# An fp32 causal convolution on TensorE: its band matrices stored turned, with the units innermost, and read from memory as the moving operand

## The chip, the core and the metric

The kernel runs on one core of a Trainium2 chip. The metric is the time of one execution on the device in microseconds. The core's engines are TensorE (PE; PEld in the profile is its loading of weights), VectorE (DVE), ScalarE (ACT), GpSimd (POOL) and SyncE (SP), which issues most of the DMAs. Each runs its own list of instructions in order; they wait for each other by semaphores.

## What is computed

A small audio tower over 2048 tokens (32 sequences of 64 tokens after folding four frames into one) of width 1024, all in float32. Three parts follow each other: a tokenizer with a dynamic convolution, an attention over each sequence, and a block of 16 small feed-forward heads. The change is in the first. Cut to it, the reference is:

```
h = xf @ W_proj + b_proj                       # xf: 32 x 64 x 1024
y = layernorm(h, ln_g, ln_b)
w = softmax((y @ W_wgen + b_wgen).reshape(B, 64, 8, 5))
yp = pad(y, 4 tokens in front)
taps = stack([yp[:, k:k + 64] for k in range(5)])
conv[b, t, head, :] = sum over k of taps[k, b, t, head, :] * w[b, t, head, k]
out = h + relu(conv @ W_ff + b_ff)
```

So for each sequence and head the convolution is a product with a 64 x 64 matrix that has five weights in each row, a band, and zeros elsewhere.

## The kernel before

The kernel is written by hand, engine by engine: there is no scheduler, and the order of each engine's instructions is that of the code. Tokens are treated in four chunks (CH) of 512 columns; a chunk holds eight sequences, two in each of four tiles (TILES) of 128 tokens. Activations lie with the 1024 features on the partitions, in eight blocks of 128; a block is a head of the convolution. One head and one tile make a *unit*, 32 units in a chunk.

Large products are made from two parts of each operand (high and low, in the type fp32r) by three matmuls, `split3` (lines 333 to 335); the small ones of the convolution take plain fp32.

**The bands.** At the end of a chunk's gates (`gates`, lines 1199 to 1230) VectorE has five weights for each token and unit in `wk5`, 128 tokens x 32 units x 5. SyncE writes them into a zeroed area of device memory, `band_s`, each token's row shifted by one place against the one before (`band_skew`, two DMAs). Read back in rows (`band_load`, four DMAs), the area gives the band matrices: `band0` for chunk 0, `band` for the others, 64 x 2 partitions with 16 matrices of 128 columns. In them the tokens of the output are on the partitions, but the matmul wants the tokens of the input there. So TensorE transposes them: in `turn(n, h)`, beside the four transposes of the head's activations (line 1571, into a bank of PSUM from which ScalarE copies to `yt`), it transposes two 128 x 128 pieces of the band (line 1581) into bank 1, and VectorE copies the result to `ar` (`band_evac`, line 1253). `conv(n, h)` then makes 16 matmuls of 64 x 64 x 64 (line 1600, each shown as two in the trace), with the activations `yt` as the weights and the band `ar` as the moving operand. They are laid on the four quarters of the array: two halves of rows by the sequence, two halves of columns by half a head. The result is evacuated twice: ScalarE writes the high part (`conv_high`, line 876), VectorE the low part (`conv_low`, line 1258).

**The order around it.** On TensorE the projections of all chunks come first (`a_step`). Chunk 0's convolution stands alone: `turn` of head h + 1, then `conv` of head h, eight times. The convolution of chunk c + 1 is interleaved with the third group (`A_GROUPS[2]`, two of the eight output blocks) of the feed-forward of chunk c: six matmuls of `split3`, `turn` of a head, `conv` of the head before, eight times (`b_step`). In chunk 0's feed-forward GpSimd splits the weights into high and low parts as they are loaded (line 327), after a wait for the last band transposes of chunk 0, because `band0` lies where the low parts go. On VectorE the copy of the first band of chunk 2 stands behind the gates of chunk 3. On SyncE `band_skew` and `band_load` stand in the same queue as the stores and loads of the stages.

Of the kernel before, what the change touches and what calls it, by code (L numbers as in the profile page):

```python
# [6 lines left out]
SEQ = FRAMES // STRIDE  # L7
# [21 lines left out]
ROW = P + TAPS - 1  # L29
BAND = SEQ * (ROW + 1) + SEQ  # L30


def audio_tower(nc, x_t, w_proj, w_ff, w_gen, w_qkv_t, w_o_t, up, down, vecs, perm, *outs):
# [9 lines left out]
    band_s = nc.dram_tensor("band_s", [CH, UNITS * BAND], F32, kind="Internal").ap()  # L43

    ctx = ExitStack()
    with ctx:
# [5 lines left out]
        def sem(name):  # L52
# [25 lines left out]
        wk5 = place("wk5", [P, UNITS, TAPS], F32, CONST + 6016)  # L78
# [20 lines left out]
        zero = place("zero", [P, UNITS * BAND // P], F32, R2 + 48 * KIB)  # L99
# [3 lines left out]
        band0 = place("band0", [P, UNITS // 2, P], F32, R2 + 48 * KIB)  # L103
# [9 lines left out]
        ar = place("ar", [P, 2, N // 2], F32, E + 8 * KIB)  # L113
        band = place("band", [P, UNITS // 2, P], F32, E + 16 * KIB)
# [72 lines left out]
        band_ld = [[sem(f"band_ld{n}{i}") for i in range(2)] for n in range(2)]  # L187
        yt_mm, at_mm, yt_ev, ar_ev = (
            sem(s) for s in ("yt_mm", "at_mm", "yt_ev", "ar_ev"))
# [264 lines left out]
        def _(sp):  # L454
# [57 lines left out]
            def band_skew(n):  # L512
                sp.wait_ge(sm5, n * 8 + 8)
                sp.wait_ge(band_zeroed, 16 * min(n + 2, CH))
                for s in range(2):
                    dst = band_s[n].rearrange("(u n) -> u n", u=UNITS)[:, s * SEQ:s * SEQ + SEQ * (ROW + 1)]
                    dst = dst.rearrange("u (q n) -> q u n", q=SEQ)[:, :, 0:TAPS]
                    sp.dma_start(dst, wk5[s * SEQ:(s + 1) * SEQ, :, :]).then_inc(skewed, 16)

            def band_load(n):  # L520

                sp.wait_ge(skewed, 32 * (n + 1))
                if n == 0:
                    sp.wait_ge(band_zeroed, 16 * CH)
                elif n == 1:
                    sp.wait_ge(a_mm, CH * KB)
                else:
                    sp.wait_ge(at_mm, n * KB)
                src = band_s[n].rearrange("(u n) -> u n", u=UNITS)[:, TAPS - 1:TAPS - 1 + SEQ * ROW]
                src = src.rearrange("(m a) (q n) -> a q m n", a=2, q=SEQ)[:, :, :, 0:P]  # L530
# [160 lines left out]
        def _(g):  # L691
# [36 lines left out]
            g.wait_ge(at_mm, 8)  # L728
# [416 lines left out]
        def _(v):  # L1145
# [54 lines left out]
            def gates(n):  # L1200

                since(v, lgt_mm, n, 1, 1)
                since(v, skewed, n - 1, 32, 32)
# [25 lines left out]
                v.tensor_tensor(wk5[:, :, :], wk5[:, :, :], su5[:, :].unsqueeze(2).to_broadcast(per),  # L1229
# [32 lines left out]
            for h in range(CONV_HEADS + 1):  # L1262
                if h < CONV_HEADS:
                    band_evac(0, h)
# [3 lines left out]
            def b_step(c):  # L1268
# [16 lines left out]
                for h in range(CONV_HEADS + 1):  # L1285
                    if h < CONV_HEADS:
                        band_evac(c + 1, h)
# [188 lines left out]
        def _(pe):  # L1476
# [82 lines left out]
            def turn(n, h):  # L1559
# [9 lines left out]
                y, b = db[n], band0 if n == 0 else band  # L1569
# [380 lines left out]
```

## Time and profile before

| | us |
|---|---|
| median of 3 runs | 996.25 (995.29 to 996.93) |
| the profiled execution, its own time | 1000.3 |
| its span, from the first to the last instruction | 997.8 |
| TensorE busy | 959.8 |
| VectorE / ScalarE / GpSimd busy | 507.4 / 426.6 / 401.4 |
| convolution of chunk 0 | about 215 to 232 |
| convolutions of chunks 1, 2, 3 | about 267 to 291, 329 to 359, 392 to 415 |

The profile of the one execution is read in several views. The page gives shares of the span. Groups by line say what a kind of instruction costs in all. The timeline gives the start of each piece of work and its length, and behind it in brackets how long the engine was idle and what ended that. Matmuls overlap, so the length of one (the time until its result is there) is longer than the step from its start to the next start; costs of TensorE are read from starts.

### The profile page before, as it was taken

The numbers are of one execution on the slowest core, as the hardware profiler recorded it, in microseconds if no ns is written. First come the engines' busy times: TensorE is split into PE (matmuls) and PEld (weight loads), VectorE is DVE, ScalarE is ACT, GpSimd is POOL, SyncE is SP. The second block draws the span as 40 slices with busy tenths as digits, with TensorE's granted clock in tenths as the row PEclk, the third lists the DMA queues.
The fourth block names the chain that finished last, engine by engine and source line by source line (L and its number), as shares of the span: only waits on it lengthen the run. The fifth ranks groups of instructions, "written<-read, shape, count | busy, mean of one in ns | idle before, by whom it ended". The sixth has DMA issues, their size and how long they took to land.

```text
span 997.8 us, 15717 instructions
## 1 busy us (share of the span) xinstructions
PE 959.8 (96%) x6108; PEld 713.8 (72%) x6108; DVE 507.4 (51%) x841; ACT 426.6 (43%) x756; POOL 401.4 (40%) x324
## 2 busy tenths in 40 slices
PE   7999999999999799999999999999999999999996
PEld 5777878777777688788778878878887877533331
DVE  6144444478545610454466256257154468759451
ACT  6144444464552542444444244234232232467553
POOL 1124242435651113535352352342023278668632
PEclk9899999999999999999999999999999999999999
DMA  8550908286345225418300300200024976724521
GB/s 287 199 203 1 184 34 176 61 151 170 127 138 153 92 43 162 139 64 302 120 11 12 106 2 21 106 1 22 29 81 157 265 264 235 272 92 127 175 79 63
DMA packets 74919, 122.87 MB, mean 123 GB/s; under 512 B 29143, under 2 KB 38359, under 8 KB 70878
## 3 DMA queue, kind: packets, MB, share of 16 engines
q1 hardware_dynamic: 68686, 104.93, 35.0%
q0 software_dynamic: 5120, 16.78, 4.9%
q8 instruction: 48, 0.79, 0.3%
q10 hardware_dynamic: 1040, 0.16, 0.1%
q14 instruction: 25, 0.20, 0.1%
HBM read 79.36 MB, written 42.50 MB: 122 GB/s over the span
## 4 chain that ended last, share of the span: by engine, by line
PE 79%; DVE 5%; POOL 5%; issue 4%; ACT 3%; DMA 2%; SPq 0%; POOLq 0%; ACTq 0%; DVEq 0%
PE bank L333 20%; PE bank L334 19%; PE bank L335 19%; PE bank L1848 6%; PE bank L1857 6%; POOL vacc L369 2%; DMA stage<-w_proj 2%; POOL wf_l L327 2%; DVE yr_l L1197 2%; PE bank L1600 2%; DVE sq L414 1%; ACT sq L419 1%; PE bank L1730 1%; PE bank L435 1%; ACT yr_h L857 1%
## 5 line engine op out<-in xcount | busy, mean ns | idle before, releaser
L369 POOL TENSOR_TENSOR vacc<-vacc,sq 128x512 f32<-128x512 f32 x72 | 96.8, 1344 | 41.6 <-ACT sq L419 28.3
L333 PE MATMUL bank<-xa_h,wp_h 128*128 128x512 f32 x256 | 104.1, 406 | 7.1 <-DVE xa_l L1148 7.1
L333 PE MATMUL bank<-cv_h,wf_h 128*128 128x512 f32 x256 | 104.9, 410 | 4.1 <-DVE lg L1212 2.4
L334 PE MATMUL bank<-xa_l,wp_h 128*128 128x512 f32 x256 | 101.8, 398 | 0.0
L335 PE MATMUL bank<-xa_h,wp_l 128*128 128x512 f32 x256 | 101.7, 397 | 0.0
L334 PE MATMUL bank<-cv_l,wf_h 128*128 128x512 f32 x256 | 100.5, 393 | 0.0
L335 PE MATMUL bank<-cv_h,wf_l 128*128 128x512 f32 x256 | 100.4, 392 | 0.0
L1129 ACT ACTIVATE gt<-bank 128x512 f32<-128x512 f32 x128 | 66.2, 602 | 54.1 <-PE bank L1848 54.0
L735 POOL TENSOR_TENSOR fo<-fo,res 128x512 f32<-128x512 f32 x32 | 42.3, 1337 | 112.6 <-ACT fo L881 69.6
L1848 PE MATMUL bank<-dd,up_f 64*128 64x512 f32 x256 | 64.9, 625 | 0.4 <-ACT gt L1129 0.4
L397 POOL TENSOR_TENSOR acc<-acc,ho 128x512 f32<-128x512 f32 x24 | 34.2, 1424 | 72.4 <-ACT ho L852 70.1
L333 PEld LDWEIGHTS bank<-xa_h,wp_h 128*128 128x128 f32 x256 | 49.3, 192 | 18.9 <-DVE xa_l L1148 7.1
L1857 PE MATMUL bank<-gt,dn_f 128*64 128x512 f32 x256 | 62.2, 608 | 0.0
L333 PEld LDWEIGHTS bank<-cv_h,wf_h 128*128 128x128 f32 x256 | 48.3, 189 | 17.2 <-issue 6.2
L419 ACT ACTIVATE sq<-sq 128x512 f32<-128x512 f32 x56 | 34.5, 637 | 53.3 <-DVE sq L414 53.3
L334 PEld LDWEIGHTS bank<-xa_l,wp_h 128*128 128x128 f32 x256 | 49.4, 193 | 10.9 <-issue 0.7
L800 POOL DMA_INDIRECT out<-hg,rows x32 | 36.8, 1151 | 50.5 <-DVE hg L1460 48.8
L335 PEld LDWEIGHTS bank<-xa_h,wp_l 128*128 128x128 f32 x256 | 49.3, 193 | 10.7
L1315 DVE TENSOR_SCALAR qk<-bank,vec 128x512 f32<-128x512 f32 x16 | 12.0, 750 | 87.2 <-PE bank L335 87.1
L335 PEld LDWEIGHTS bank<-cv_h,wf_l 128*128 128x128 f32 x256 | 48.3, 189 | 10.5
L334 PEld LDWEIGHTS bank<-cv_l,wf_h 128*128 128x128 f32 x256 | 48.4, 189 | 9.9 <-issue 0.9
L333 PE MATMUL bank<-xc_h,wq_h 128*128 128x512 f32 x128 | 53.5, 418 | 0.0
(178 smaller groups left out, 2173.7 us busy)
## 6 DMA issues: line engine op xcount, KB each, us to landing
xs<-x_t SPq DMA_DIRECT2D x32, 256.0 KB, 6.2
h_s<-ho SPq DMA_DIRECT2D x8, 1024.0 KB, 5.0
res<-h_s SPq DMA_DIRECT2D x32, 256.0 KB, 3.6
h_s<-fo SPq DMA_DIRECT2D x32, 256.0 KB, 2.4
dc<-h_s SPq DMA_DIRECT2D x4, 2048.0 KB, 8.9
h<-h_s SPq DMA_DIRECT2D x8, 1024.0 KB, 8.1
h_s<-h SPq DMA_DIRECT2D x8, 1024.0 KB, 5.3
band_s<-zero SPq DMA_DIRECT2D x4, 1072.0 KB, 8.5
```

What stands on the lines that cost most here:

```text
L327: e.tensor_tensor(l, st, h.bitcast(F32), ALU.subtract)\
L333: pe.matmul(o, wh, xh, start=start, stop=False)
L334: pe.matmul(o, wh, xl, start=False, stop=False)
L335: return pe.matmul(o, wl, xh, start=False, stop=stop)
L369: g.tensor_tensor(vacc[:, :], t[:, 0, :] if k == 1 else vacc[:, :], t[:, at, :], ALU.add).then_inc(ln_vac, 1)
L397: g.tensor_tensor(acc[:, :], blk(0) if k == 1 else acc[:, :], blk(k), ALU.add).then_inc(ln_sum, 1)
L419: act.activation(d, d, ACT.Square).then_inc(ln_sq, 1)
L735: g.tensor_tensor(fo[m % 4][:, :], fo[m % 4][:, :], res[:, m % 2, :], ALU.add).then_inc(ff_add, 1)
L800: g.indirect_dma_start(out=outs[c], out_offset=bass.IndirectOffsetOnAxis(ap=rows[:, k:k + 1], axis=0), in_=hg[c % 3][:, k, :], in_offset=N ...
L1129: act.activation(gt[a % 2][:, i, :], bank[i][:, :], ACT.Gelu).then_inc(gelu_ok, 1)
L1848: mm = pe.matmul(bank[2 * blk + j][:, :], up_f[r, a, cols], dd[r, a, :], start=True, stop=True)
L1857: pe.matmul(bank[4 + a % 2][side, :], dn_f[:, FFB * a + 2 * head + blk, :], gt[a % 2][:, i, :], start=blk == 0, stop=blk == 1).then_inc(g_ ...
```

## The change

The band area gets another layout. For each of the two sequences of a tile there are 68 lines of 64 places of 32 floats: line = token of the input (four of padding in front), place = token of the output, and the 32 units innermost. A weight of tap k of output token q goes to line q + k, place q. Read back in lines, the band has the input tokens on the partitions, as the matmul wants them, so the transposes into bank 1, the copies to `ar` and their semaphores are gone, and `conv` reads `band[:, :, h * TILES + t]`, 64 floats that lie 32 floats apart.

`wk5` is laid out tap by tap. `band_skew` is ten DMAs of 64 x 32 floats in place of two of 64 x 32 x 5; `band_load` is two DMAs of 64 x 2048 floats in place of four of 64 x 8 x 128. The waits that told that the band had been transposed (`at_mm`) now tell that it has been used (`cv_mm`).

```
-BAND = SEQ * (ROW + 1) + SEQ
+LINE = SEQ * UNITS
+SEQ_ROWS = SEQ + TAPS - 1
+BAND = P * 2192
...
-        wk5 = place("wk5", [P, UNITS, TAPS], F32, CONST + 6016)
+        wk5 = place("wk5", [P, TAPS, UNITS], F32, CONST + 6016)
-        band = place("band", [P, UNITS // 2, P], F32, E + 16 * KIB)
+        band = place("band", [P, SEQ, UNITS], F32, E + 16 * KIB)
...
             def band_skew(n):
                 sp.wait_ge(sm5, n * 8 + 8)
                 sp.wait_ge(band_zeroed, 16 * min(n + 2, CH))
                 for s in range(2):
-                    dst = band_s[n].rearrange("(u n) -> u n", u=UNITS)[:, s * SEQ:s * SEQ + SEQ * (ROW + 1)]
-                    dst = dst.rearrange("u (q n) -> q u n", q=SEQ)[:, :, 0:TAPS]
-                    sp.dma_start(dst, wk5[s * SEQ:(s + 1) * SEQ, :, :]).then_inc(skewed, 16)
+                    for tap in range(TAPS):
+                        at = (s * SEQ_ROWS + tap) * LINE
+                        dst = band_s[n][at:at + SEQ * (LINE + UNITS)].rearrange("(q n) -> q n", q=SEQ)[:, 0:UNITS]
+                        sp.dma_start(dst, wk5[s * SEQ:(s + 1) * SEQ, tap, :]).then_inc(skewed, 16)
             def band_load(n):
-                sp.wait_ge(skewed, 32 * (n + 1))
+                sp.wait_ge(skewed, 160 * (n + 1))
                 ...
-                    sp.wait_ge(at_mm, n * KB)
+                    sp.wait_ge(cv_mm, n * KB)
                 dst = band0 if n == 0 else band
-                for i in range(2):
-                    part = slice(i * UNITS // 4, (i + 1) * UNITS // 4)
-                    for a in range(2):
-                        sp.dma_start(dst[a * SEQ:(a + 1) * SEQ, part, :], src[a][:, part, :])\
-                          .then_inc(band_ld[n % 2][i], 16)
+                for s in range(2):
+                    at = (s * SEQ_ROWS + TAPS - 1) * LINE
+                    sp.dma_start(dst[s * SEQ:(s + 1) * SEQ, :, :],
+                                 band_s[n][at:at + SEQ * LINE].rearrange("(r n) -> r n", r=SEQ))\
+                      .then_inc(band_ld[n % 2], 16)
...
-            g.wait_ge(at_mm, 8)
+            g.wait_ge(cv_mm, 8)
             for u in range(U_FF, U_V):
                 unit_lo(g, u)
...
-                v.tensor_tensor(wk5[:, :, :], lg5[:, :, :], valid[:, :].unsqueeze(1).to_broadcast(per),
+                turned_wk = wk5[:, :, :].rearrange("p k u -> p u k")
+                v.tensor_tensor(turned_wk, lg5[:, :, :], valid[:, :].unsqueeze(1).to_broadcast(per),
                                 ALU.mult).then_inc(sm5, 1)
...
-            def band_evac(n, h):
-                since(v, at_mm, n, 8, h + 1)
-                since(v, cv_mm, n, 8, h - 1)
-                v.tensor_copy(ar[:, h % 2, :], bank[AT_BANK][:, 0:N // 2]).then_inc(ar_ev, 1)
...
             def turn(n, h):
                 ...
-                if h % 4 == 0:
-                    pe.wait_ge(band_ld[n % 2][h // 4], 32 * (n // 2 + 1))
-                if h >= 1:
-                    pe.wait_ge(ar_ev, 8 * n + h)
-                elif n > 0:
-                    pe.wait_ge(ff_ev, 8 * (n - 1) + AT_BANK + 1)
-                for u in range(TILES // 2):
-                    mm = pe.transpose(bank[AT_BANK][:, u * P:(u + 1) * P], b[:, h * TILES // 2 + u, :],
-                                      ident[:, :])
-                mm.then_inc(at_mm, 1)
             def conv(n, h):
                 ...
                 since(pe, yt_ev, n, 8, h + 1)
-                since(pe, ar_ev, n, 8, h + 1)
+                if h == 0:
+                    pe.wait_ge(band_ld[n % 2], 32 * (n // 2 + 1))
+                b = band0 if n == 0 else band
                 ...
                             mm = pe.matmul(bank[cv_banks(n, h)[s]][halves[f], t * SEQ:(t + 1) * SEQ],
                                            yt[halves[s], h % 2, col:col + SEQ],
-                                           ar[halves[s], h % 2, t * SEQ:(t + 1) * SEQ], start=True, stop=True)
+                                           b[halves[s], :, h * TILES + t], start=True, stop=True)
```

How TensorE's instructions stand now is shown at chunk 1. Before, one head there, with the turn of the head after it: `ident,db_next` are transposes of activations, `ident,band` those of the band, `ar,yt` the convolution.

```order
L1571 MATMUL bank<-ident,db_next 128x128 [waits yt_ev,y_b]
L1571 MATMUL bank<-ident,db_next 128x128 x3
L1581 MATMUL bank<-ident,band 128x128 [waits ar_ev]
L1581 MATMUL bank<-ident,band 128x128
L1600 MATMUL bank<-ar,yt 64x64 [waits ar_ev,yt_ev,cv_lo]
L1600 MATMUL bank<-ar,yt 64x64 x15
L333 MATMUL bank<-cv_h,wf_h 128x512
```

On the same engine at the same place of the changed kernel:

```order
L1561 MATMUL bank<-ident,db_next 128x128 [waits yt_ev,y_b]
L1561 MATMUL bank<-ident,db_next 128x128 x3
L1582 MATMUL bank<-band,yt 64x64 [waits yt_ev,cv_lo]
L1582 MATMUL bank<-band,yt 64x64 x15
L332 MATMUL bank<-cv_h,wf_h 128x512
```

The two transposes and the wait for `ar_ev` are gone; the rest keeps its order.

VectorE at the start of chunk 2's convolution, before: the last steps of the gates of chunk 3 (softmax sum, its reciprocal, the weights `wk`) and the copies to `ar` behind them.

```order
L1223 TENSOR_REDUCE su_63<-lg_64 128x32 [waits exp5]
L1225 RECIPROCAL su_63<-su_63 128x32 [waits sm5]
L1226 TENSOR_TENSOR wk_65<-lg_64,valid 128x160
L1229 TENSOR_TENSOR wk_65<-wk_65,su_63 128x160 [waits sm5]
L1253 COPY ar<-bank 128x256 [waits cv_mm,at_mm] x2
L1258 TENSOR_TENSOR cv_l<-bank,cv_h 128x4x64 [waits cv_hi] x2
```

And VectorE there in the changed kernel:

```order
L1221 TENSOR_REDUCE su_63<-lg_64 128x32 [waits exp5]
L1223 RECIPROCAL su_63<-su_63 128x32 [waits sm5]
L1225 TENSOR_TENSOR wk_65<-lg_64,valid 128x32x5
L1228 TENSOR_TENSOR wk_65<-wk_65,su_63 128x32x5 [waits sm5]
L1252 TENSOR_TENSOR cv_l<-bank,cv_h 128x4x64 [waits cv_hi] x32
```

No copy stands between the gates and the low parts of the convolution any more.

SyncE's queue at the bands of chunk 3, before:

```order
L566 DMA h_s<-fo_106 128x512 [waits ff_add]
L518 DMA band_s<-wk_65 64x32x5 [waits band_zeroed,sm5]
L518 DMA band_s<-wk_65 64x32x5
L535 DMA band<-band_s 64x8x128 [waits at_mm,skewed]
L535 DMA band<-band_s 64x8x128 x3
L562 DMA res<-h_s 128x512 [waits ff_add] x2
```

SyncE's queue at the bands of chunk 3, now:

```order
L564 DMA h_s<-fo_105 128x512 [waits ff_add]
L518 DMA band_s<-wk_65 64x32 [waits band_zeroed,sm5]
L518 DMA band_s<-wk_65 64x32 x9
L532 DMA band<-band_s 64x2048 [waits cv_mm,skewed]
L532 DMA band<-band_s 64x2048
L560 DMA res<-h_s 128x512 [waits ff_add] x2
```

Ten writes and two loads stand ahead of the two loads of the residual (`res`).

## Rows read from the trace of the kernel before

**Rows 1.** The page, busy engines and the chain by engine.

```profile
PE 959.8 (96%) x6108; PEld 713.8 (72%) x6108; DVE 507.4 (51%) x841; ACT 426.6 (43%) x756; POOL 401.4 (40%) x324
...
PE 79%; DVE 5%; POOL 5%; issue 4%; ACT 3%; DMA 2%; SPq 0%; POOLq 0%; ACTq 0%; DVEq 0%
```

**Rows 2.** TensorE's groups by line and shape: operation, count | busy us, mean ns.

```profile
L1600 PE MATMUL bank<-ar,yt 64*64 64x64 f32 x1024 | 22.8, 226 | 4.4 <-issue 3.3 <-ACT fo L881 0.7 <-DVE ar L1253 0.4
...
L1581 PE MATMUL bank<-ident,band 128*128 128x128 f32 x64 | 12.3, 274 | 2.7 <-DVE ar L1253 2.6
```

**Rows 3.** Timeline of TensorE in chunk 1: start, length, line.

```profile
272.85 0.60 PE L1571 MATMUL bank<-ident,db_next 128*128 128x128 f32 x4
273.29 0.38 PE L1581 MATMUL bank<-ident,band 128*128 128x128 f32 x2
273.60 0.69 PE L1600 MATMUL bank<-ar,yt 64*64 64x64 f32 x32
274.22 0.50 PE L333 MATMUL bank<-cv_h,wf_h 128*128 128x512 f32 x1
...
275.72 0.60 PE L1571 MATMUL bank<-ident,db_next 128*128 128x128 f32 x4
```

**Rows 4.** The same in chunk 0.

```profile
220.67 0.69 PE L1600 MATMUL bank<-ar,yt 64*64 64x64 f32 x32
...
222.10 0.69 PE L1600 MATMUL bank<-ar,yt 64*64 64x64 f32 x32
```

**Rows 5.** Timeline of ScalarE, the first copies of chunks 0 and 1.

```profile
218.56 1.07 ACT L871 ACTIVATE yt<-bank 128x512 f32<-128x512 f32 x2
...
270.04 0.59 ACT L871 ACTIVATE yt<-bank 128x512 f32<-128x512 f32 x1
```

**Rows 6.** Timeline of TensorE at the start of chunk 2.

```profile
337.09 0.44 PE L1581 MATMUL bank<-ident,band 128*128 128x128 f32 x2 [2.57 <-DVE ar L1253]
337.46 0.99 PE L1600 MATMUL bank<-ar,yt 64*64 64x64 f32 x32
338.39 0.79 PE L333 MATMUL bank<-cv_h,wf_h 128*128 128x512 f32 x1
338.98 0.63 PE L334 MATMUL bank<-cv_l,wf_h 128*128 128x512 f32 x1
339.40 0.63 PE L335 MATMUL bank<-cv_h,wf_l 128*128 128x512 f32 x1
```

**Rows 7.** Timeline of ScalarE there.

```profile
336.11 1.09 ACT L871 ACTIVATE yt<-bank 128x512 f32<-128x512 f32 x2
```

**Rows 8.** Chain in order of time: start, length, what.

```profile
293.11 0.86 PE bank L379 x2
```

**Rows 9.** Timeline of weight loads, columns together, and apart.

```profile
194.24 0.97 PEld L435 LDWEIGHTS bank<-mean_w,vacc 128*128 128x128 f32 x8 [1.37 <-POOL vacc L369]
...
807.52 1.94 PEld L435 LDWEIGHTS bank<-mean_w,vacc 128*128 128x128 f32 x8 [0.85 <-DVE h L1404]
```

**Rows 10.** Windows: window, us, busy of PE, PEld, DVE, ACT, POOL, granted clock, DMA.

```profile
337.40:340.80 3.40, 3.40 (x40) 2.74 (x39) 1.18 (x3) 0.66 (x2) 1.17 (x2) 0.54 0.86 287
```

**Rows 11.** Timeline of GpSimd behind chunk 0's convolution.

```profile
230.30 12.28 POOL L327 TENSOR_TENSOR wf_l<-stage,wf_h 128x512 fp32r<-128x512 f32 x8 [11.54 <-PE bank L1581]
```

**Rows 12.** Waits of TensorE, 214 to 270 us: total, times, longest.

```profile
PE bank L333 <- POOL wf_l L327: 1.6, 3, 0.8
```

**Rows 13.** Timeline of SyncE, band writes and loads, chunks 0 and 3.

```profile
98.89 1.72 SPq L518 DMA_DIRECT2D band_s<-wk  x2
...
361.84 0.32 SPq L566 DMA_DIRECT2D h_s<-fo  x1
362.26 1.74 SPq L518 DMA_DIRECT2D band_s<-wk  x2
...
370.98 2.63 SPq L535 DMA_DIRECT2D band<-band_s  x4
```

**Rows 14.** Lines writing wk5: duration ns min/median/max, first and last start.

```profile
L1226 DVE TENSOR_TENSOR wk<-lg,valid x4: 261/262/263, 98.2 to 335.1; 128x160 f32<-128x160 f32 x4
```

More of the change, by code:

```diff
@@ L28 @@
 UNITS = TILES * CONV_HEADS
-ROW = P + TAPS - 1
-BAND = SEQ * (ROW + 1) + SEQ
+LINE = SEQ * UNITS
+SEQ_ROWS = SEQ + TAPS - 1
+BAND = P * 2192
 def audio_tower(nc, x_t, w_proj, w_ff, w_gen, w_qkv_t, w_o_t, up, down, vecs, perm, *outs):
@@ L42, in audio_tower @@
     stat_s = nc.dram_tensor("stat_s", [2 * CH, 2, N], F32, kind="Internal").ap()
-    band_s = nc.dram_tensor("band_s", [CH, UNITS * BAND], F32, kind="Internal").ap()
+    band_s = nc.dram_tensor("band_s", [CH, BAND], F32, kind="Internal").ap()
     ctx = ExitStack()
@@ L98, in audio_tower @@
         ho = place("ho", [P, KB, N], F32, R2 + 16 * KIB)
-        zero = place("zero", [P, UNITS * BAND // P], F32, R2 + 48 * KIB)
+        zero = place("zero", [P, BAND // P], F32, R2 + 48 * KIB)
         mean_t = place("mean_t", [P, N], F32, E + 52 * KIB)
         db0 = place("db0", [P, KB, N], F32, R2 + 32 * KIB)
-        band0 = place("band0", [P, UNITS // 2, P], F32, R2 + 48 * KIB)
+        band0 = place("band0", [P, SEQ, UNITS], F32, R2 + 48 * KIB)
         wf_h = place("wf_h", [P, KB, D], F32R, R2)
@@ L112, in audio_tower @@
         yt = place("yt", [P, 2, N], F32, E)
-        ar = place("ar", [P, 2, N // 2], F32, E + 8 * KIB)
-        band = place("band", [P, UNITS // 2, P], F32, E + 16 * KIB)
+        band = place("band", [P, SEQ, UNITS], F32, E + 16 * KIB)
         yr_h = place("yr_h", [P, 2, N], F32R, E + 32 * KIB)
@@ L186, in audio_tower @@
         sm5, exp5, skewed = (sem(s) for s in ("sm5", "exp5", "skewed"))
-        band_ld = [[sem(f"band_ld{n}{i}") for i in range(2)] for n in range(2)]
-        yt_mm, at_mm, yt_ev, ar_ev = (
-            sem(s) for s in ("yt_mm", "at_mm", "yt_ev", "ar_ev"))
+        band_ld = [sem(f"band_ld{n}") for n in range(2)]
+        yt_mm, yt_ev = sem("yt_mm"), sem("yt_ev")
         cv_mm, cv_hi, cv_lo, ff_mm, ff_ev, ff_add = (
@@ L1202, in gates @@
                 since(v, lgt_mm, n, 1, 1)
-                since(v, skewed, n - 1, 32, 32)
+                since(v, skewed, n - 1, 160, 160)
                 per = [P, UNITS, TAPS]
@@ L1225, in gates @@
                 v.reciprocal(su5[:, :], su5[:, :]).then_inc(sm5, 1)
-                v.tensor_tensor(wk5[:, :, :], lg5[:, :, :], valid[:, :].unsqueeze(1).to_broadcast(per),
+                turned_wk = wk5[:, :, :].rearrange("p k u -> p u k")
+                v.tensor_tensor(turned_wk, lg5[:, :, :], valid[:, :].unsqueeze(1).to_broadcast(per),
                                 ALU.mult).then_inc(sm5, 1)
                 since(v, sm5, n, 8, 7)
-                v.tensor_tensor(wk5[:, :, :], wk5[:, :, :], su5[:, :].unsqueeze(2).to_broadcast(per),
+                v.tensor_tensor(turned_wk, turned_wk, su5[:, :].unsqueeze(2).to_broadcast(per),
                                 ALU.mult).then_inc(sm5, 1)
@@ L1262, in _ @@
             for h in range(CONV_HEADS + 1):
-                if h < CONV_HEADS:
-                    band_evac(0, h)
                 if h > 0:
@@ L1285, in b_step @@
                 for h in range(CONV_HEADS + 1):
-                    if h < CONV_HEADS:
-                        band_evac(c + 1, h)
                     if h > 0:
@@ L1568, in turn @@
                     pe.wait_ge(yt_ev, 8 * n + h - 1)
-                y, b = db[n], band0 if n == 0 else band
+                y = db[n]
                 for t in range(TILES):
@@ L1881 @@
 A_GROUPS = [(0, 1, 2), (3, 4, 5), (6, 7)]
-YT_BANKS, AT_BANK, CV_BANKS = (0, 2), 1, ((3, 4), (6, 7))
+YT_BANKS, CV_BANKS = (0, 2), ((3, 4), (6, 7))
 MEAN_AFTER, MEAN_BANK = 3, 5
```

2 lines of the change are left out of this document (removed).

## The prediction, made before the changed kernel ran

> **What bounds the kernel now.** I read the page first: TensorE is busy 96% of the span and carries 79% of the chain that ended last [rows 1]. Then the groups by line and shape, for what the change touches on TensorE: 1024 small matmuls of the convolution and 64 transposes of band matrices [rows 2]. Then the timeline of TensorE in the two kinds of convolution stage. In chunks 1 to 3 a head's transposes and convolution stand between six matmuls of the feed-forward, back to back: the reader is to see that the next thing always starts when the last has been issued, one head each 2.87 us (272.85 to 275.72) [rows 3]. In chunk 0 nothing stands between, and a head takes 1.43 us (220.67 to 222.10) [rows 4]. So in all four stages TensorE itself is the bound, and what the change takes from it or gives to it counts in full, except where TensorE waits for another engine. All of the change lies between 215 and 415 us; the rest is untouched. The sum is made as a difference: the profiled execution took 1000.3 us (span 997.8), the median of the runs 996.25, and I put the difference on the median.
>
> **What is removed.** Two transposes for each head, 32 heads. Four transposes of the same shape take 0.44 us from start to the next start (272.85 to 273.29), so two take 0.22 [rows 3]. Behind them stand 0.31 us up to the first convolution matmul, 0.22 for the pair and about 0.1 that any change from transposes to the small matmuls will still cost. Not every pair is on the path. In chunks 0 and 1 the pairs of heads 0 and 1 stand ahead of the first convolution, which waits for ScalarE's copy of the turned activations (218.56 and 270.04) [rows 5]; there 6 pairs count. In chunk 3 all 8 count. In chunk 2 TensorE waited 2.57 us for VectorE's copy of the first band, which stood behind the softmax of the gates; the convolution began at 337.46 [rows 6]. Now it needs ScalarE's copy alone, whose first of two ends about 336.65 (half of the 1.09 us from 336.11) [rows 7], so it begins 0.8 us sooner, and 6 pairs count behind it. Sum: (6 + 6 + 6 + 8) x 0.22 + 0.8 = 6.5 us. VectorE also loses 32 copies; outside chunk 2 it had idle time there, so they are worth nothing.
>
> **What is made dearer.** The moving operand of the convolution was `ar`, 64 floats in a row. Now it is `b[halves[s], :, h * TILES + t]`: units are innermost, 32 of them, so one float in each 128 bytes. No row shows a moving operand read so. Bounds from the nearest rows:
> Nothing (0 us) is possible, as TensorE takes fp32 slowly anyway: two matmuls of 512 fp32 columns take 0.86 us, 0.84 ns a column [rows 8].
> Half pace, first row: TensorE loaded eight fp32 weights of 128 columns from `vacc` in 0.97 us where the columns lie side by side, and in 1.94 us where they lie 16 bytes apart [rows 9]. That is 0.95 ns more a column, on the other read path of the same engine. The 32 matmuls of a head, 64 columns each, would take 32 x 64 x 0.84 = 1.7 us one after another, and take 0.62 [rows 3]; so the four quarters of the array (two halves of rows, two of columns) work at once, in 8 rounds. 8 x 64 x 0.95 = 0.49 us more a head.
> Half pace, second row: in the one head that ran while the granted clock averaged 0.54 (nearly all of it the lower level, 1.2 GHz) the same 32 matmuls took 0.93 us up to the next start (337.46 to 338.39), not 0.62 [rows 6, 10]. There each column took twice as long, for 0.31 us more, as part of the 0.62 is not column time.
> I take 0.36 us a head: nearer to the second, which is the same instruction, and above it, as loads of weights read the same memory. 32 x 0.36 = 11.5 us; with the bounds 9.9 to 15.7.
>
> The Trainium skill has a rule that speaks against this change (Advanced Engine Details and Errata, section Memory Cachelines): memory lines are of 16 bytes, full pace needs at least two hits on a line, and fp32 with one hit pays. The rows of the weights agree with it, 1.94 against 0.97 us [rows 9]; no row here shows it for the moving side. By the rule the change loses 3.4 to 9.2 us, as case B below; without it, it gains 6.5, as case A.
>
> **What moves at no cost.** GpSimd's splitting of the feed-forward weights waited for the last band transposes (it began at 230.30, a head before the end of the stage) [rows 11]; now it waits for the last convolution. The first feed-forward matmul of chunk 0 needs its first result and comes about 1.4 us after the convolution's end, not at once. What hides it: in that chunk TensorE later waits 1.6 us in three places for the same splitting [rows 12], whose second half hangs on VectorE's chain from the end of the convolution, not on GpSimd's start. TensorE comes 1.4 us later to waits of 1.6. If that cover is gone it costs 1.4 us.
> SyncE issues 10 writes of weights where there were 2, and 2 loads where there were 4, and the zeroed area grows 2%. The 2 took 1.72 and 1.74 us; a plain store is issued in 0.32 us, so ten take 3.2 to 8.7 [rows 13]. Behind them in chunks 0 to 2 stands the store of the projection's first half; its buffer is written again a chunk later. In chunk 3 the load of the band and two residual loads stand behind: the load of bands waited until 370.98 for writes issued at 362.26 in pieces of 20 bytes; with pieces of 128 it is likely sooner, and even 7 us later the band, first read when chunk 3's convolution begins some 20 us behind, is in time. The waits of the band load for the last convolution in place of the last transposes lie earlier than its other wait in chunks 2 and 3. VectorE writes `wk5` scattered, 0.26 us an operation today [rows 14]; twice that is under 1 us a chunk, with idle time behind it.
>
> **Sum.** +11.5 - 6.5 = +5.0 us: 996.25 + 5.0 = 1001.3 us. With the bounds, 9.9 - 6.5 = +3.4 to 15.7 - 6.5 = +9.2, and 1.4 more without cover: 999.7 to 1006.9 for this case.
>
> **The rivals.**
> A, the scattered read is free: fp32 at 0.84 ns a column leaves time to fetch. Then -6.5 us, and up to 1.4 more if the clock no longer falls after the shorter wait in chunk 2 (six matmuls 0.42 us apart instead of 0.25, and 0.31 us in one head, are 1.4 us) [rows 3, 6]. 988.3 to 989.8, say 989.3. For it: the slow pace of fp32. Against it: the weights were read no faster than that either and still doubled. It decides from under 0.20 us a head, where 32 times it equals 6.5. This is the faster side.
> B, half pace in each quarter: the forecast.
> C, half pace and the two halves of columns share the read: both stream the same partitions of the band at the same time, where before each line served four columns. Then a round takes four times 64 x 0.84 ns, 8 x 3 x 54 ns = 1.29 us more a head: 41.3 - 6.5 = +34.8, 1031; partly shared, 1010 to 1030. Against it: nothing but that loads of weights run beside without trouble; no row has two such streams.
> The Trainium skill (TensorE: Matmul & The Clock Gate, section Weight-path perf modes) gives column tiles read buses of their own, which is for B and against C; no row here shows it.
> D, the change does not do what it says, a new wait: the band must be there at the first convolution instead of the first transpose, later than before, so no.
>
> **How the numbers follow.** A 0.20, B 0.50, C 0.22 with its partly shared forms, 0.08 for a result near no change (half pace at its cheapest and the clock held: 3.4 - 1.4 = +2.0, less a little waiting saved). The likeliest is B: 1001.3, its own range 998 to 1007. The range that leaves out no more than A is 993 to 1031. Faster by over 0.2% (2 us, about what a measurement can tell): 0.20. Within: 0.08. Slower: 0.72.
>
> **What would show it.** The group of the convolution matmuls: start to the next start per head 0.93 to 1.1 us for B, 0.62 for A, about 1.9 for C. The transposes and the copies to `ar` gone; a head in chunks 1 to 3 at 2.96 to 3.14 us for B, 2.65 for A, 3.9 for C. In chunk 2 the convolution starting on ScalarE's copy. Three short waits for GpSimd in chunk 0 turned into one of about 1.4 us at its start. Wrong in another way: TensorE waiting for a band load, or for residuals after the ten writes.

## The result: slower by 1.27%, and the profile after

| | before | after |
|---|---|---|
| median (runs) | 996.59 us (4) | 1009.38 us (4), 1006.83 to 1010.14 |
| ratio, 95% interval | | 1.0127 [1.0103, 1.0150] |
| profiled execution, its span | 1000.3, 997.8 | 1006.83, 1005.0 |
| mean granted clock | 0.987 | 0.986 |

The direction was forecast, the size was not: +12.8 us in the medians, where +5.0 was predicted. The range of 993 to 1031 holds the time; the forecast case's own range, up to 1007, ends below it.

The two profiles of the changed kernel used below are `after` and, from a later run of the same kernel, `after_again` ("second profile"). The groups by line and shape after, for what the change touches on TensorE (columns as in [rows 2]):

```profile
L1582 PE MATMUL bank<-band,yt 64*64 64x64 f32 x1024 | 38.6, 304 | 5.0 <-issue 3.2 <-ACT fo L879 1.8
```

The 64 transposes of [rows 2] have no line any more. The 1024 small matmuls are there as before, each 304 ns long instead of 226. Busy time says little of the cost, as they overlap; the steps between starts say it. Timeline of TensorE in chunk 1 after, against [rows 3]:

```profile
273.37 0.60 PE L1561 MATMUL bank<-ident,db_next 128*128 128x128 f32 x4
273.90 1.18 PE L1582 MATMUL bank<-band,yt 64*64 64x64 f32 x32
275.01 0.50 PE L332 MATMUL bank<-cv_h,wf_h 128*128 128x512 f32 x1
...
276.50 0.60 PE L1561 MATMUL bank<-ident,db_next 128*128 128x128 f32 x4
```

From the start of the transposes to the convolution it is now 0.53 us where it was 0.75: the pair of band transposes is worth the predicted 0.22. From the convolution's start to the next start it is 1.11, and between 1.10 and 1.19 in the heads of chunks 1 to 3 of both profiles (1.14 in the mean), where it was 0.62: about 0.51 us more, not 0.36. A head takes 3.13 us, not 2.87.

**By stage.** From the first turning transposes to the end of the last convolution, read from the starts in TensorE's timeline (start of the transposes of chunk 0, first feed-forward matmul, first convolution matmul of chunks 1, 2 and 3, first start behind the last convolution):

| us | before | after | after, second profile |
|---|---|---|---|
| first turning begins | 215.25 | 212.27 | 214.04 |
| chunk 0's convolution | 16.58 | 19.81 | 19.88 |
| to chunk 1 | 38.90 | 38.67 | 38.62 |
| chunk 1 to 2 | 66.73 | 68.83 | 68.77 |
| chunk 2 to 3 | 57.16 | 57.98 | 59.53 |
| chunk 3's convolution | 20.07 | 22.87 | 22.87 |
| these together | 199.44 | 208.16 | 209.67 |
| rest of the span | 583.1 | 584.6 | 585.5 |

The first line varies by up to 5 us from one execution to the next: it was 210.45 in an experiment whose code is that of the kernel before up to there. So the tables below compare the stretch "together", not spans.

**GpSimd and TensorE behind chunk 0.** GpSimd's timeline after, against [rows 11], with VectorE's beside it:

```profile
230.67 13.18 POOL L326 TENSOR_TENSOR wf_l<-stage,wf_h 128x512 fp32r<-128x512 f32 x8 [14.64 <-PE bank L1582]
```
```profile
231.71 12.68 DVE L1265 TENSOR_TENSOR db_late<-ho,mean 128x512 f32<-128x512 f32 x8
```

TensorE's waits from 214 to 270 us (line, who ended them: total, times, longest), and two of them in its timeline:

```profile
PE bank L332 <- POOL wf_l L326: 3.0, 4, 1.5
```
```profile
232.08 0.47 PE L332 MATMUL bank<-cv_h,wf_h 128*128 128x512 f32 x1 [1.51 <-POOL wf_l L326]
...
249.41 0.47 PE L332 MATMUL bank<-cv_h,wf_h 128*128 128x512 f32 x1 [0.73 <-POOL wf_l L326]
```

The new wait of 1.51 us at the start of the feed-forward is there, as predicted. But the three waits of [rows 12] are there as well, 1.52 us against 1.6: the new one has not been paid out of them.

**Chunk 2.** Timeline of TensorE, against [rows 6]:

```profile
335.24 0.70 PE L332 MATMUL bank<-cv_h,wf_h 128*128 128x512 f32 x1 [2.60 <-DVE lg L1210]
...
337.86 1.02 PE L1561 MATMUL bank<-ident,db_next 128*128 128x128 f32 x4
339.58 1.21 PE L1582 MATMUL bank<-band,yt 64*64 64x64 f32 x32 [0.69 <-ACT fo L879]
```

The wait for `ar` is gone; ScalarE ends the last wait, as predicted. (The row names its write of `fo`; behind that ScalarE copied to `yt`, two in 1.09 us from 338.87, and the convolution starts when the first of them is done.) How much that gains depends on where the half clock falls. Here it covers the six matmuls and the transposes ahead of the wait (335.24 to 337.86, 2.62 us). In the second profile these ran at full clock, then TensorE waited 2.28 us for ScalarE and the half clock came behind the convolution's start; the stage from chunk 2 to 3 is 1.55 us longer. So there is a shorter form of the stage and a longer one, and the kernel before ran in the longer. The same two forms come up in the experiments with either kind of reading (chunk 2 to 3 in 53.86 or 55.5 us with the cheap one), so differences of 1.6 us there belong to neither.

**SyncE**, chunk 3, against [rows 13]:

```profile
365.62 7.37 SPq L518 DMA_DIRECT2D band_s<-wk  x10
374.20 1.10 SPq L532 DMA_DIRECT2D band<-band_s  x2
375.35 1.06 SPq L560 DMA_DIRECT2D res<-h_s  x2
```

Ten writes took 7.37 us in the queue (predicted 3.2 to 8.7), the loads 1.10 instead of 2.63. No engine waits for a band, and TensorE for no residual load. VectorE's two writes of `wk5` rose from 0.26 to 0.39 and 0.45 us (medians).

### The profile page after: what moved, and what is told of

Its sections match the earlier page's. It is cut to its first block, busy times and chain, and to the rows that moved or that the text cites. A ratio compares the mean times of both kernels' runs of the same rounds, so it can differ in the third digit from the quotient of the medians.

```text
span 1005.0 us, 15538 instructions
## 1 busy us (share of the span) xinstructions
PE 968.3 (96%) x6044; PEld 718.5 (71%) x6044; DVE 497.2 (49%) x809; ACT 426.6 (42%) x756; POOL 402.4 (40%) x324
## 4 chain that ended last, share of the span: by engine, by line
PE 81%; DVE 5%; issue 4%; POOL 4%; ACT 3%; DMA 2%; SPq 0%; POOLq 0%; ACTq 0%; DVEq 0%
PE bank L332 20%; PE bank L334 19%; PE bank L333 19%; PE bank L1830 6%; PE bank L1839 6%; PE bank L1582 3%; DMA stage<-w_proj 2%; POOL wf_l L326 2%; DVE yr_l L1195 2%; POOL vacc L368 1%; PE bank L434 1%; PE bank L1712 1%; DVE sq L413 1%; ACT sq L418 1%; ACT yr_h L855 1%
## 5 line engine op out<-in xcount | busy, mean ns | idle before, releaser
L1252 DVE TENSOR_TENSOR cv_l<-bank,cv_h 128x256 fp32r<-128x256 f32 x64 | 24.2, 420 | 111.9 <-ACT cv_h L874 111.9
```

## The experiments

Theory after the result: the scattered reading costs 0.51 us a head, 16.3 us in all; the removed transposes and chunk 2's start give 6.5 back as predicted; GpSimd's later start costs about 1.5. That makes +11.3. Rival: the reading costs less in the sum, and waits behind it (GpSimd, DMAs, the clock) make the rest.

### How far apart the elements may lie

The changed kernel, with nothing but the moving operand changed, so that it takes 64 floats lying 4, 8 or 16 B apart (they are then not those of the band, so the convolution's values are others), and the changed kernel once more, 128 B apart, on the same chip.

```
+ flat = b[:, :, :].rearrange("p q u -> p (q u)")
- b[halves[s], :, h * TILES + t]
+ flat[halves[s], SEQ * (h * TILES + t):SEQ * (h * TILES + t) + SEQ]      # x_step1: 4 B
+ flat[...].rearrange("p (m q j) -> p m q j", q=SEQ, j=2)[:, .., :, ..]    # x_step2: 8 B
+ the same with j=4                                                         # x_step4: 16 B
```

> The changed kernel, but the moving operand of the convolution is 64 floats that lie side by side in the same band tile (other numbers than the right ones, so the output is wrong; nothing else differs). Theory S (scattered reads): in the trace of the changed kernel a head's convolution takes 1.11 to 1.18 us to the next start where it took 0.62; here it takes 0.62 again, 32 x 0.51 = 16.3 us less than the changed kernel: about 993 us, ratio to the kernel before 0.997. Theory E (the time is elsewhere: GpSimd's later start, ten writes in SyncE's queue, the clock): convolution not under 1 us or, if it is, the time stays over 1003.

> As x_step1, but the 64 floats lie 8 bytes apart (other numbers than the right ones, output wrong). If what costs is a new line of 16 bytes for each float, two floats share a line here and the convolution takes 0.62 us a head, the time is that of x_step1, about 993. If any gap costs, the convolution takes 1.1 us and the time is about 1009. In proportion to lines touched (half as many as at 16 bytes): 0.8 us, 999.

> As x_step1, but the 64 floats lie 16 bytes apart (output wrong). If the price is that of a line for each float, it is paid in full from 16 bytes on: convolution 1.13 us a head and the time of the changed kernel, about 1009. If it grows with the distance (128 bytes in the changed kernel), the convolution takes 0.62 to 0.9 us and the time is 993 to 1002.

> The changed kernel unchanged, beside the others on the same chip, to see how its time spreads: 1007 to 1010 us, ratio 1.010 to 1.015. Its profile showed a span only 7.2 us above that of the profile before, its median of runs is 12.8 above; if the difference lies in the profile of before being one of its slower runs, the ratio here is again 1.012 and the convolution takes 1.11 to 1.18 us a head.

| elements apart | one head, start to next start | first turning to last convolution | rest | median (runs), ratio to before |
|---|---|---|---|---|
| before (`ar`, 4 B) | 0.62 us | 199.4 us | 583.1 | 995.69 (19) |
| 4 B | 0.63 | 192.8 | 589.8 | 996.21 (10), 1.0002 [0.9983, 1.0021] |
| 8 B | 0.63 | 196.2 | 590.6 | 997.82 (10), 1.0013 [0.9996, 1.0030] |
| 16 B | 1.07 | 206.0 | 585.4 | 1005.13 (4), 1.0086 [1.0070, 1.0103] |
| 128 B | 1.14 | 209.7 | 585.5 | 1007.52 (4), 1.0104 [1.0085, 1.0123] |

Timelines of TensorE in chunk 1, at 4 B, at 8 B and at 16 B:

```profile
270.08 0.70 PE L1583 MATMUL bank<-band,yt 64*64 64x64 f32 x32
270.71 0.50 PE L332 MATMUL bank<-cv_h,wf_h 128*128 128x512 f32 x1
```
```profile
271.47 0.70 PE L1583 MATMUL bank<-band,yt 64*64 64x64 f32 x32
272.09 0.50 PE L332 MATMUL bank<-cv_h,wf_h 128*128 128x512 f32 x1
```
```profile
273.47 1.14 PE L1583 MATMUL bank<-band,yt 64*64 64x64 f32 x32
274.54 0.50 PE L332 MATMUL bank<-cv_h,wf_h 128*128 128x512 f32 x1
```

At 8 B three heads of chunk 0 ran at half clock (1.06 us each) and chunk 2 took its longer form (at 4 B the shorter), which makes its stretch longer than at 4 B; all other heads took 0.63. The price is one step between 8 and 16 B, 0.44 us a head; a distance eight times as large adds 0.07. This is the theory's main term, isolated. The Trainium skill (Advanced Engine Details and Errata, section Memory Cachelines) has lines of 16 bytes and wants at least two hits on one: the step lies where it puts it.

The row at 4 B tells a second thing. Its time was expected at 993 us and was 996.2. The convolution stretch is 6.6 us shorter than before, and the whole time is no shorter: the rest is 6.7 us longer. (That the 6.6 come so near to the 6.5 of the removed work is chance: TensorE's new wait of 1.51 us for GpSimd is in them, and the shorter form of chunk 2, worth 1.6, makes up for it.) Something behind the convolutions takes a gain back; it is looked for below.

### What the quarters of the array share

One of the two column halves left out (16 matmuls a head; half of the convolution's positions are not computed), with the scattered and with the side by side reading.

```
- for f in range(2):
+ for f in range(1):
```

> The changed kernel with one of the two column halves of the convolution left out: 16 matmuls of 64 columns a head instead of 32, read from the bands as they are stored (128 B from one element to the next). From the start of a head's matmuls to the next instruction the changed kernel shows 1.14 us. If the price hangs on what one pair of quarters streams by itself (each quarter reads at its own pace): 1.1 us again. If the readings of the column halves share one path, so that the total of elements read counts: 0.57 us or a little over. No time is forecast beyond the conv rows; the output leaves out half of the convolution's positions.

> The kernel before with the bands read as they are stored, side by side, without transposes and copies, and one of the two column halves left out: 16 matmuls of 64 columns a head. With all 32 the side by side reading took 0.62 us from a head's start to the next instruction. If that is the pace of issuing matmuls one after the other: 0.31 us. If it is the pace of each quarter's own stream: 0.62 us again. The output leaves out half of the convolution's positions and the turning of the bands.

Timelines of TensorE in chunk 1, scattered and side by side:

```profile
273.91 1.08 PE L1582 MATMUL bank<-band,yt 64*64 64x64 f32 x16
274.92 0.50 PE L332 MATMUL bank<-cv_h,wf_h 128*128 128x512 f32 x1
```
```profile
270.35 0.68 PE L1583 MATMUL bank<-band,yt 64*64 64x64 f32 x16
270.96 0.50 PE L332 MATMUL bank<-cv_h,wf_h 128*128 128x512 f32 x1
```

Half of the matmuls take 1.01 us against 1.14 with all, and 0.61 against 0.62. So in both readings each column half goes at the pace of its own stream (whether the two row halves, which read different partitions, share anything was not tried). The column halves share next to nothing: side by side nothing, scattered 0.13 us. Case C of the prediction, shared reading, has at most that in it.

### GpSimd's later start

The kernel before with the later wait alone, and the changed kernel without it (the first four weight halves split after the last turning transposes, the others after the last convolution).

```
- g.wait_ge(at_mm, 8)                  # y_before_late, in the kernel before
+ g.wait_ge(cv_mm, 8)
```
```
- g.wait_ge(cv_mm, 8)                  # y_after_early, in the changed kernel
+ g.wait_ge(yt_mm, 8)
  for u in range(U_FF, U_V):
+     if u == U_FF + 4:
+         g.wait_ge(cv_mm, 8)
      unit_lo(g, u)
```

> The kernel before with one part of the change alone: GpSimd's split of the feed-forward weights waits for the last convolution of chunk 0 (cv_mm) and not for the last band transposes (at_mm). My prediction held that this costs nothing, as TensorE's later waits of 1.6 us absorb it. Theory W (VectorE shares its memory port with GpSimd, so VectorE's chain in chunk 0 ends with GpSimd's, not with the convolution): GpSimd starts 1.5 us later, TensorE waits 1.3 to 1.5 us for the first split, and the three waits of 1.6 us stay: +1.3 to 1.6 us from the end of chunk 0's convolution to the first matmul of chunk 1's. Theory of the prediction: 0 to 0.3 us. In the median that is 997.2 against 995.7, at the edge of what runs can tell; the trace decides.

> The changed kernel, but GpSimd splits the first four weights as soon as the activations of chunk 0 are turned (yt_mm; they lie over these, not over the band) and waits for the convolution before the fifth. Theory W: the stretch from the first convolution of chunk 0 to the first of chunk 1 is 1.4 to 1.6 us shorter than in the changed kernel (54.2 us there), the time about 1006 against 1007.5. Theory of the prediction (absorbed anyway): same stretch, 1007.5.

| | first turning to chunk 1's convolution | GpSimd's eight halves, start to end | VectorE's eight `db_late` | TensorE's waits for `wf_l` | median (runs), ratio |
|---|---|---|---|---|---|
| before | 55.48 us | 230.30 to 242.58 | 11.29 us | 1.6 | 996.15 (29) |
| before, late | 59.00 | 228.96 to 242.09 | 12.64 | 1.7 | 997.99 (12), 1.0011 [0.9993, 1.0029] |
| after | 58.48 | 230.67 to 243.85 | 12.68 | 3.0 | 1.0127, 1.0104 |
| after, early | 56.57 | 228.51 to 240.81 | 10.84 | 1.3 | 1005.89 (6), 1.0096 [1.0073, 1.0118] |

In the changed kernel the early start takes 1.9 us from the stage and 1.7 from TensorE's waits. The medians can't tell it apart from the changed kernel (the intervals overlap), so its size rests on the traces. Timelines of VectorE in the kernel before and in that run:

```profile
233.05 11.29 DVE L1273 TENSOR_TENSOR db_late<-ho,mean 128x512 f32<-128x512 f32 x8
```
```profile
231.73 10.84 DVE L1267 TENSOR_TENSOR db_late<-ho,mean 128x512 f32<-128x512 f32 x8
```

VectorE's eight operations start at 231.7 in the changed kernel with and without the edit (231.71 and 231.73) and take 12.68 or 10.84 us, by how long GpSimd works beside them. So VectorE's chain, on which the second half of the weights hangs, follows GpSimd's start after all, and the later waits move along with it.

The counter-test in the kernel before is no clean one. The new wait of 1.51 us came, and two of the later ones went; but TensorE then ran its first feed-forward matmuls at half clock, and so came later to them. Timeline of TensorE:

```profile
227.42 1.44 PE L1600 MATMUL bank<-ar,yt 64*64 64x64 f32 x64
230.37 0.63 PE L333 MATMUL bank<-cv_h,wf_h 128*128 128x512 f32 x1 [1.51 <-POOL wf_l L327]
230.79 0.63 PE L334 MATMUL bank<-cv_l,wf_h 128*128 128x512 f32 x1
```

In that stage it lost 3.5 us against the kernel before, but the half clock had already set in two heads earlier (the head at 225.13 ran at 0.50), behind a pause of 1.66 us inside a head's matmuls that the edit does not explain, and the median moved by less than its interval. So its time neither shows nor refutes the 1.5. Its rows do show what the edit does to the chain behind: VectorE's eight operations take 12.64 us instead of 11.29, and the second half of the weights begins 17.1 us behind the convolution's end (228.86 to 245.93), as in the changed kernel, where the kernel before has 15.7 and the changed kernel with the early start 15.3 (230.58 to 245.85).

### What takes the gain back: a load behind the convolutions

With the cheap reading TensorE waits at the first sum of the next part. Its timeline there (x_step1), and GpSimd's:

```profile
409.74 2.05 PE L346 MATMUL bank<-acc,mean_w 128*128 128x512 f32 x2 [2.52 <-issue]
```
```profile
400.22 1.29 POOL L338 TENSOR_TENSOR acc<-dc 128x512 f32<-128x512 f32 x1 [10.15 <-DMA dc<-h_s]
401.60 8.04 POOL L341 TENSOR_TENSOR acc<-acc,dc 128x512 f32<-128x512 f32 x6
```

The wait is put down to "issue", but it ends 0.1 us behind GpSimd's sum (409.64), and that one waited 10.15 us for the load of `dc`, issued at 390.62 behind the stores and residual loads of chunk 2. In the kernel before the sum ended at 415.99 and was wanted at 416.87, only 0.9 us of room, as its timelines of GpSimd and TensorE show:

```profile
407.89 8.10 POOL L342 TENSOR_TENSOR acc<-acc,dc 128x512 f32<-128x512 f32 x6
```
```profile
416.87 1.02 PE L347 MATMUL bank<-acc,mean_w 128*128 128x512 f32 x2
```

The edit issues the load right after the last band load; once with the cheap reading (whose values are those of x_step1), once in the kernel before.

```
  band_load(CH - 1)
+ c_load(0)
...
- if m == 5 and c == CH - 2:
-     c_load(0)
```

> As x_step1 (moving operand side by side, wrong numbers), with one more edit: SyncE loads chunk 0's rows for the attention (c_load(0)) right behind the load of the last bands, some 25 us earlier. In x_step1 the convolutions ended 9.8 us sooner than in the profile before and the end came only 3.1 us sooner; TensorE waited 2.5 us for the mean of these rows at about 407 and ran at the lower clock behind it. Theory N (this load and GpSimd's seven adds are the next bound, 19 us from the issue of the load): the wait goes, the stretch after the last convolution falls from 589.8 us by 3 to 5, the time from 996.2 to about 992. Rival (the rest is longer for another reason, such as the feed-forward at the end): 996.

> The kernel before with one edit: the load of dc for chunk 0 of the next stage is issued right after the last band load, instead of two residual loads later. Control for the run that paired this edit with cheap convolutions. Theory (the load became the bound only because the convolutions ended sooner): the first use of the sum waits 0.x us at most in the kernel before, so at most 1 us is gained: 995 to 996 us. Rival (the late load binds the kernel before as well): the same 4.5 us or so are gained, 991.7 us, and the gain of that run over the kernel before belongs to the load and not to the convolutions.

| | first turning to last convolution | rest | median (runs), ratio |
|---|---|---|---|
| x_step1 | 192.8 us | 589.8 | 996.21, 1.0002 [0.9983, 1.0021] |
| x_step1, early load | 193.2 | 585.3 | 992.44 (10), 0.9969 [0.9951, 0.9987] |
| before, early load | 199.1 | 583.7 | 995.66 (12), 0.9993 [0.9978, 1.0007] |

GpSimd's timeline with cheap reading and early load:

```profile
389.18 1.28 POOL L338 TENSOR_TENSOR acc<-dc 128x512 f32<-128x512 f32 x1
390.54 8.07 POOL L341 TENSOR_TENSOR acc<-acc,dc 128x512 f32<-128x512 f32 x6
```

TensorE's wait is gone and 4.5 of the 6.7 us are back; the other 2.2 are not explained. The kernel before gains nothing that can be measured from the same edit. So the load became the bound because the convolutions ended sooner, and most of what a free reading would have brought was lost there.

### Keeping the removal and paying for a copy

The changed kernel with one copy a chunk that lays the bands side by side (GpSimd for chunks 0 and 2, VectorE for 1 and 3), and the same with GpSimd's early start and the early load.

```
+ def pack(e, n):
+     e.wait_ge(band_ld[n % 2], 32 * (n // 2 + 1))
+     if n > 1:
+         e.wait_ge(cv_mm, 8 * n)
+     src, dst = (band0, ac0) if n == 0 else (band, ac)
+     e.tensor_copy(dst[:, :, :], src[:, :, :].rearrange("p q u -> p u q")).then_inc(ac_ok, 1)
...
- b[halves[s], :, h * TILES + t]
+ b[halves[s], h * TILES + t, :]        # b is ac0 or ac
```

> The changed kernel, and one copy a chunk on an engine that has time (GpSimd for chunks 0 and 2, VectorE for 1 and 3) lays the band side by side, 32 x 64 floats a partition, before the convolution reads it. Output right. Theory S: a head's convolution takes 0.62 us, the time is that of x_step1, 996, unless the copies delay a chain: GpSimd's copy of 2048 scattered floats takes 3 to 6 us, VectorE's 2 to 4.5. If the scattered read were not the cause: 1007.

> The changed kernel with three edits: one copy of a chunk's bands that lays them side by side (GpSimd for chunks 0 and 2, VectorE for 1 and 3) so that the matmuls read with a step of 4 B; GpSimd's feed-forward weight halves started after the convolution's turned input as before, all of it only from the fifth half on after the convolution of chunk 0; the load of dc for chunk 0 of the next stage issued right after the last band load. My theory: the three costs are separate and add up. From the 998.8 us of the copy alone, 4.5 us go with the early load (the span after the last convolution was 585.3 us with it and 589.8 without) and 1.9 with GpSimd's start (56.6 against 58.5 us from the first turning to the first convolution of chunk 1): 992.4 us, faster than before by 0.4%. Rival: the copy kernel's lateness behind the convolution (592.5 us) is set by GpSimd, which has the copy of chunk 2 as extra work, and an earlier load changes nothing: 997 to 999 us.

| | first turning to last convolution | rest | median (runs), ratio |
|---|---|---|---|
| r_pack | 195.5 us | 592.5 | 998.76 (10), 1.0027 [1.0009, 1.0045] |
| r_pack_all | 195.7 | 583.4 | 995.17 (12), 0.9990 [0.9978, 1.0002] |

One of the 12 executions of r_pack_all took 5343 us, with no cause on record; the ratio leaves it out, and the median would be 994.9 without it.

The copies in r_pack, timelines of GpSimd and VectorE (2048 floats from each partition, read 128 B apart), and what stands behind the second:

```profile
189.19 3.85 POOL L457 COPY ac<-band 128x2048 f32<-128x2048 f32 x1
...
258.14 3.71 POOL L328 TENSOR_TENSOR wf_l<-stage,wf_h 128x512 fp32r<-128x512 f32 x2 [1.91 <-ACT wf_h L322]
```
```profile
257.37 2.10 DVE L457 COPY ac<-band 128x2048 f32<-128x2048 f32 x1
```
```profile
260.75 0.47 PE L334 MATMUL bank<-cv_h,wf_h 128*128 128x512 f32 x1 [1.41 <-POOL wf_l L328]
```

With one copy the heads run at 0.62 us again, and most of the loss is gone: from 1.0104 to 1.0027. Of the 2.7 us by which the stretch is longer than in x_step1, 1.1 are such a neighbour's price: VectorE's copy slows GpSimd's split (two in 3.71 us, 2.55 in x_step1), and TensorE waits 1.41 us for it instead of 0.24. Behind the convolutions TensorE waited 3.99 us for the sum of `dc`; the early load takes 9.1 us from the rest, more than in x_step1, and the rival's "nothing" is refuted. Of r_pack_all's stretch, GpSimd's early start gave 1.5 us in chunk 0 (18.36 to 16.89), and chunk 2 met the longer form (55.48 instead of 53.86), which took it back. Against the 992.4 us forecast its median lacks 2.8, and one profile of each does not say why: in the profiles stretch and rest together fell by 8.9 us, more than the 6.4 forecast, but the first turning began 3.8 us later (214.08 against 210.33). By its median it is the best version that computes the whole, but it can't be told from the kernel before.

## Why the prediction was right and where it failed

**The removed work, -6.5 us: right.** 0.22 us for a pair in chunk 1's rows; with reading side by side (x_step1) chunk 3's convolution took 18.72 us against 20.07, 1.35 less where 6 pairs make 1.32; in chunk 2 the convolution began 2.87 us behind the turning's start in the second profile (338.44 to 341.31), against 3.54 before (333.92 to 337.46): 0.7 sooner, 0.8 predicted. Over the whole stretch x_step1 was 6.6 us shorter; with GpSimd's wait of 1.51 taken out and chunk 2 in its longer form (1.6) that is 6.5 again.

**The dearer reading, +11.5 us: the step that failed, by size.** It measured 0.51 us a head, 16.3 in all. Both bounds were drawn, and the upper one (0.49, from the weights read 16 B apart) was nearly exact: 8 rounds of 64 columns for 0.51 us are 1.0 ns more a column against its 0.95. What failed is the choice of 0.36, nearer to the lower bound as "the same instruction", and the lower bound itself. It came from the head at 337.46, under an average clock of 0.54 over 3.4 us. But a finer cut of that window (columns as in [rows 10]) shows that head's first part at full clock:

```profile
337.40:337.60 0.20, 0.20 (x10) 0.14 (x12) 0.03 (x1) 0.00 (x0) 0.20 (x1) 1.00 0.92 348
337.60:337.80 0.20, 0.20 (x17) 0.20 (x19) 0.20 (x1) 0.00 (x0) 0.20 (x1) 0.68 1.04 379
337.80:338.40 0.60, 0.60 (x26) 0.48 (x21) 0.19 (x1) 0.00 (x0) 0.03 (x1) 0.50 1.04 300
```

A head wholly at half clock takes 1.06 us, as TensorE's timeline in y_before_late shows, whose granted clock there was 0.50:

```profile
225.13 1.13 PE L1600 MATMUL bank<-ar,yt 64*64 64x64 f32 x32
226.19 1.08 PE L1571 MATMUL bank<-ident,db 128*128 128x128 f32 x4
```

That is 0.44 more and not 0.31. Nor was it the same mechanism (last section). The nearer neighbour was the row of the weights: there too the distance of the elements was what differed.

**GpSimd's later start, 0 us: the second step that failed.** The wait came as priced, 1.51 us against 1.4. Its cover did not hold: the prediction took VectorE's chain to run from the convolution's end whatever GpSimd does. The rows show it 1.4 us longer (12.68 against 11.29) when GpSimd works beside it from its start, and the second half of the weights began 17.1 us behind the convolution's end (230.57 to 247.67) instead of 15.7 (231.90 to 247.62). "1.4 if that cover is gone" stood in the text and was left out of the sum.

**SyncE and VectorE, 0 us: right**; TensorE waits for no band and no residual load, and GpSimd's waits for residual loads came to 44.4 and 42.2 us in the two profiles, against 42.9 before.

**The sum** with these sizes: 16.3 - 6.5 + 1.5 = +11.3 us. Measured: ratios of 1.0127 [1.0103, 1.0150] and 1.0104 [1.0085, 1.0123], that is +12.7 and +10.4 us; the sum lies between them. In the profiles it is less even: +8.7 and +10.2 in the stretch, +1.5 and +2.4 in the rest, against the one profile of before. That the stretch shows less than the sum has two reasons. In the kernel before, one head of chunk 0 stood still inside its matmuls, with no wait that the profile names, and took 2.05 us to the next start instead of 0.62:

```profile
225.87 0.69 PE L1600 MATMUL bank<-ar,yt 64*64 64x64 f32 x30
227.66 0.32 PE L1600 MATMUL bank<-ar,yt 64*64 64x64 f32 x2 [1.11 <-issue]
```

The changed kernel has no such pause, which is 1.4 us in its favour and was in no term (x_step1 has one again, 1.80 us for a head; its cause is not known). And in the first profile chunk 2 took its shorter form, 1.6 us. With these, 9.9 and 8.3 us stand against the measured 10.2 and 8.7. What stays open is the 1.5 to 2.4 us more in the rest behind the last convolution, for which no row gave a reason.

**The rivals.** A (free reading, 989.3 us) was wrong in its premise and, more instructive, in its end: granted the free reading (x_step1) the kernel still took 996.2, since the next bound was 0.9 us behind, and 992.4 with that bound moved. The prediction counted what TensorE is spared as gained in full, and did not ask what the next consumer would wait for. The clock fell in chunk 2 with the cheap reading too, ahead of the last wait or behind it. B was the mechanism, half pace and hardly shared, at 1.14 us a head where it gave 0.93 to 1.1. C had the right question; the answer is 0.13 us a head. D did not come: the new wait is GpSimd's, not the band's.

## What to carry to other kernels

Before an operand is read in place to spare a copy, see how far apart its elements lie: fp32 at 8 B cost these matmuls nothing, at 16 B 0.44 us on 0.62. One wide copy on an engine with idle time beat the stride that the bound engine paid at each use (1.0027 against 1.0104). A layout with the wanted axis innermost would spare that copy too; here it was tried only with wrong values (x_step1).

Where two rows bound a cost, cut the window of each before choosing between them: one here mixed two clocks. And put every "if the cover is gone" to the question whether engines that run side by side slow each other, and every gain to the question of what has less room than it.

## What the runs showed of the hardware that was not expected

The scattered reading hardly feels the clock. Windows of the convolution matmuls in the changed kernel, one head at the lower level and one at the upper (window, us, busy of PE and PEld, granted clock, DMA share, GB/s):

```profile
216.50:217.70 1.20, 1.19 (x32) 1.04 (x32) 0.50 0.84 184
220.52:221.60 1.08, 1.08 (x32) 0.94 (x32) 1.00 1.13 485
```

From start to next start these two take 1.18 us (216.51 to 217.69) and 1.15 (220.52 to 221.67). Side by side a head takes 1.06 at the lower clock (0.50) and 0.62 at the upper. So the scattered reading adds 0.12 us at half clock and 0.5 at full: it has a pace of its own, about 2.2 ns a column (1.14 us over 8 rounds of 64), and by these four numbers the clock matters only where it is the slower of the two. A bound taken from a half-clock row is therefore near in number, by chance, and not in kind.

Beside each other VectorE and GpSimd are slower, by shares that a sum over one engine misses: eight operations of VectorE in 10.84, 11.29 or 12.68 us by when GpSimd started, and two of GpSimd in 2.55 or 3.71 us beside a copy on VectorE.
